# Transposed sums, norms on ScalarE, own feed-forward banks, and every second half step of one channel half weighed on GpSimd

## What was changed

- **Sums.** `sum_step` turns `prod` while it adds: eight transposing matmuls of 128 columns add to `pY`, which now has tokens on partitions. `skip_y` becomes four matmuls in the same layout, `out_y` and `turn_y` are gone, `residual1` reads `pY`, and the next batch's first `sum_step` waits for it.
- **GpSimd weighs** half 1 of every odd step, 16 of the 64 half steps. Their scans write to SBUF, `hid_sb`, two buffers; all others write to one PSUM bank `hid`, so a scan into it waits until the one before it in that bank has been weighed.
- **Banks.** `pX` and `Q` become `pF` (2), `pD` (2, decay) and `hid` (1). The feed-forward of batches 0 and 2 lies in `pF`, of 1 in `pD`, of 3 in both; the logarithm of `prep_ln` goes to the convolution's PSUM bank; the expert's second half moves from `pX` to `pA[:, 0]`, so `back1x` of a batch waits for the expert output of the one before.
- **Norms.** Both halves on ScalarE (scale `rstd`, bias `nmr` from two one-column operations, `shift`, on VectorE); the first `xn` and the last `y` of the expert and the feed-forward have both halves on VectorE.
- **Rounding** of all weights and both halves of `quant3` on ScalarE.
- **Small operations.** Two- and four-column ones are split into one-column ones with scalar operands; `factor4` becomes one of these; `am4`, `hs`, `rh`, `rk` get a copy for each batch.
- **Order.** The lists of TensorE, VectorE, ScalarE and GpSimd are written anew. Three `gate_up3`, one `expert_out` and one `stats3` move from behind the last scan to among the scans, `wmax_ctx` ahead of the first.

The core of the diff:

```diff
-        pY = psum("pY", [P, H, T])
-        pX = psum("pX", [P, 512])
+        pY = psum("pY", [P, JT, D])
         pA = psum("pA", [P, 2, 512])
-        Q = psum("Q", [P, 4, 512])
-        Qf = Q[:].rearrange("p k n -> p (k n)")
-
-        decay = Q[:, 0:2].rearrange("p h (n t) -> p h n t", n=SPS)
-        hid = Q[:, 2:4].rearrange("p h (n t) -> p h n t", n=SPS)
+        pF = psum("pF", [P, 2, 512])
+        pD = psum("pD", [P, 2, 512])
+        hid = psum("hid", [P, 512])[:]
+
+        decay = pD[:].rearrange("p h (n t) -> p h n t", n=SPS)
+
+        def ffn_pair(b, k):
+
+            return pD if b == 1 or b == NB - 1 and k else pF
+
+        def flat(pair):
+
+            return pair[:].rearrange("p k n -> p (k n)")
+
+        def pooled(s, h):
+
+            return h == 1 and s % 2 == 1
+
+        def count(g, h, by_pool):
+
+            return sum(pooled(u // H % STEPS, u % H) == by_pool for u in range(H * g + h))
 
         def turned_bank(b):
 
-            return pX[:] if b else pA[:, 0]
+            return pF[:, 0] if b else pA[:, 0]
...
-                    sp.wait_ge(S["weighed"], H * (g - 3))
+                    sp.wait_ge(S["weighed0"], count(g - 3, 0, False))
+                    sp.wait_ge(S["weighed1"], count(g - 3, 0, True))
...
-            def normalise(k, dst, src, b):
-
-                pool.wait_ge(S[f"rstd{k}"], b + 1)
-                pool.wait_ge(S[f"nm{k}"], b + 1)
-                pool.tensor_scalar(dst[:, 1], src[:, 1], nm[k][:], rstd[k][:, 1:2], ALU.add, ALU.mult).then_inc(S[READ_RSTD[k]], 1)
...
+            def weigh(b, s, h):
+
+                g = STEPS * b + s
+                pool.wait_ge(S["scanned"], H * g + h + 1)
+                if g >= 2:
+                    pool.wait_ge(S["summed"], g - 1)
+                pool.tensor_tensor(prod[:, s % 2, h].rearrange("p n t -> p (n t)"), hid_sb[:, count(g, h, True) % 2], bc[:, g % 4, 1],
+                                   ALU.mult).then_inc(S["weighed1"], 1)
...
+            drive_step(0, 2, 1); drive_step(0, 3, 0); drive_step(0, 3, 1); drive_step(0, 4, 0); weigh(0, 1, 1)
+            weigh(0, 3, 1); drive_step(0, 4, 1); drive_step(0, 5, 0); drive_step(0, 5, 1); drive_step(0, 6, 0)
...
-            def out_y(b):
-                act.wait_ge(S["y_skip"], b + 1)
-                if b > 0:
-                    act.wait_ge(S["y_turned"], b)
-                act.activation(y_sb[:], pY[:], ACT.Copy).then_inc(S["y_ready"], 1)
...
-                act.activation(q3[:, 0], y3[:, 0], ACT.Copy, scale=rc3[:, 0:1], bias=MAGIC).then_inc(S["q3a_ready"], 1)
+                for j in range(JT):
+                    act.activation(q3[:, j], y3[:, j], ACT.Copy, scale=rc3[:, j:j + 1], bias=MAGIC).then_inc(S["q3_ready"], 1)
...
+            def round_w2(h):
+                act.wait_ge(S["w1_rec"], 1)
+                act.wait_ge(S["qpad_zero"], 1)
+                act.activation(w2[:, h, 0:F], w2[:, h, 0:F], ACT.Copy, scale=w1r[:, FO + h:FO + h + 1], bias=MAGIC).then_inc(S["w2_round"], 1)
...
+            def normalise(k, dst, src, b):
+
+                act.wait_ge(S[f"nmr{k}"], JT * (b if k == 0 else b + 1))
+                for j in range(JT):
+                    act.activation(dst[:, j], src[:, j], ACT.Identity, scale=rstd[k][:, j:j + 1], bias=nmr[k][:, j:j + 1])\
+                       .then_inc(S[READ_RSTD[k]], 1)
...
-                pe.wait_ge(S["weighed"], H * (g + 1))
+                pe.wait_ge(S["weighed0"], count(g + 1, 0, False))
+                pe.wait_ge(S["weighed1"], count(g + 1, 0, True))
                 if s == 0 and b > 0:
-                    pe.wait_ge(S["y_ready"], b)
+                    pe.wait_ge(S["x1_ready"], b)
                 for n in range(SPS):
-                    ins = pe.matmul(pY[:], ident[:], prod[:, s % 2, :, n, :], start=(s == 0 and n == 0),
-                                    stop=False, skip_group_check=True)
+                    for h in range(H):
+                        for j in range(JT):
+                            ins = pe.matmul(pY[:, j, h * P:(h + 1) * P], prod[:, s % 2, h, n, j * P:(j + 1) * P], ident[:],
+                                            start=(s + n + h + j == 0), stop=False, is_transpose=True, skip_group_check=True)
                 ins.then_inc(S["summed"], 1)
 
             def skip_y(b):
 
                 for h in range(H):
-                    ins = pe.matmul(pY[:, h], cdiag[:, h, TAPS], u_t[:, b, h], start=False, stop=(h == H - 1), skip_group_check=True)
+                    for j in range(JT):
+                        ins = pe.matmul(pY[:, j, h * P:(h + 1) * P], u_t[:, b, h, j * P:(j + 1) * P], cdiag[:, h, TAPS],
+                                        start=False, stop=(h == H - 1), skip_group_check=True)
                 ins.then_inc(S["y_skip"], 1)
...
-                pe.wait_ge(S["x1_ready"], b + 1)
+                if b > 0:
+                    pe.wait_ge(S["t1_ready"], JT * b)
+                else:
+                    prep_banks_free(NB - 1)
...
-                elif b > 0:
-                    pe.wait_ge(S["t2_ready"], JT * (b - 1) + c + 1)
-                else:
-                    pe.wait_ge(S["weighed"], H * NB * STEPS)
+                if b == NB - 1:
+                    if j:
+                        pe.wait_ge(S["gf_ready"], 4 * b + c + 1)
+                elif j or c:
+                    pe.wait_ge(S["gf_ready"], 4 * b + 2 * j + c)
+                elif b == 0:
                     pe.wait_ge(S["w1_out"], 6)
+                    pe.wait_ge(S["w2_out"], 4)
+                    pe.wait_ge(S["wsb_out"], 4)
...
+            def shift(k, b):
+
+                dve.wait_ge(S[f"rstd{k}"], b + 1)
+                for j in range(JT):
+                    dve.tensor_scalar(nmr[k][:, j:j + 1], mv[k][:, j, 0:1], rstd[k][:, j:j + 1], -1.0, ALU.mult, ALU.mult)\
+                       .then_inc(S[f"nmr{k}"], 1)
...
             def scan(b, s, h):
-                u = H * (STEPS * b + s) + h
-                dve.wait_ge(S["decay_ready"], SPS * (u + 1))
-                dve.wait_ge(S["drive_ready"], u + 1)
-                if u >= 2:
-                    dve.wait_ge(S["weighed"], u - 1)
-                dve.tensor_tensor_scan(hid[:, h].rearrange("p n t -> p (n t)"),
+                g = STEPS * b + s
+                k = count(g, h, True)
+                dve.wait_ge(S["decay_ready"], SPS * (H * g + h + 1))
+                dve.wait_ge(S["drive_ready"], H * g + h + 1)
+                if not pooled(s, h):
+                    if count(g, h, False):
+                        dve.wait_ge(S["weighed0"], count(g, h, False))
+                elif k >= 2:
+                    dve.wait_ge(S["weighed1"], k - 1)
+                dve.tensor_tensor_scan(hid_sb[:, k % 2] if pooled(s, h) else hid,
                                        decay[:, h].rearrange("p n t -> p (n t)"),
                                        drive[:, s % 2, h].rearrange("p n t -> p (n t)"),
                                        0.0, ALU.mult, ALU.add).then_inc(S["scanned"], 1)
...
                 dve.wait_ge(S["scanned"], H * g + h + 1)
                 if g >= 2:
                     dve.wait_ge(S["summed"], g - 1)
-                dve.tensor_tensor(prod[:, s % 2, h].rearrange("p n t -> p (n t)"), hid[:, h].rearrange("p n t -> p (n t)"),
-                                  bc[:, g % 4, 1], ALU.mult).then_inc(S["weighed"], 1)
+                dve.tensor_tensor(prod[:, s % 2, h].rearrange("p n t -> p (n t)"), hid, bc[:, g % 4, 1], ALU.mult)\
+                   .then_inc(S["weighed0"], 1)
...
             def residual1(b):
-                dve.wait_ge(S["y_turned"], b + 1)
-                dve.tensor_tensor(x_sb[:, b], x_sb[:, b], pA[:, 0].rearrange("p (j d) -> p j d", j=JT), ALU.add).then_inc(S["x1_ready"], 1)
+                dve.wait_ge(S["y_skip"], b + 1)
+                dve.tensor_tensor(x_sb[:, b], x_sb[:, b], pY[:], ALU.add).then_inc(S["x1_ready"], 1)
...
-                dve.tensor_scalar(sc1[:, 0:2], am1[:, 0:2], XEPS, 1.0 / QMAX, ALU.max, ALU.mult).then_inc(S["sc1x_ready"], 1)
+                for j in range(JT):
+                    dve.tensor_scalar(sc1[:, j:j + 1], am1[:, j:j + 1], XEPS, 1.0 / QMAX, ALU.max, ALU.mult).then_inc(S["sc1x_ready"], 1)
...
-                dve.tensor_tensor(rk[:, j:j + 1], rh[:, j:j + 1], k3[:, b, j:j + 1], ALU.mult).then_inc(S["rk_ready"], 1)
+                dve.tensor_scalar(rk[:, b, j:j + 1], rh[:, b, j:j + 1], k3[:, b, j:j + 1], QMAX, ALU.mult, ALU.mult).then_inc(S["rk_ready"], 1)
```

517 lines of the change are left out of this document (241 added, 276 removed).

## The program it belongs to

```python
def attn(x):                       # a state-space block, 16 states per channel
    u = causal_conv(x, conv_w) + conv_b
    dt, B, C = split(u @ xproj_w.T)            # 128 + 16 + 16
    delta = softplus(dt @ dtproj_w.T + dtproj_b)
    A = -exp(A_log)
    # over time, for every channel d and state n:
    h = exp(delta * A) * h + delta * B * u
    y = sum over n of C * h
    return y + u * D_skip
def xattn(x, fside, ctx):          # per batch, int8 SmoothQuant linears
    gate, up = split(smooth_quant_linear(x, fside))
    return smooth_quant_linear(silu(gate) * up, ctx)
def ffn(x):                        # int8 quantised activations and weights, width 704
    gate, up = split(quant(x) @ quant(w_gate_up).T)
    return quant(silu(gate) * up) @ quant(w_down).T
x = x + attn(layernorm(x))
x = x + xattn(layernorm(x), fside, ctx)
x = x + ffn(layernorm(x))
```

## Baseline

| | |
|---|---|
| median of the runs | 250.36 us |
| the profiled execution | 251.69 us, its span 249.9 us |
| VectorE | busy 220.4 us, 88% of the span |
| TensorE matmuls | 168.8 us, 68% |
| ScalarE | 144.7 us, 58% |
| GpSimd | 144.6 us, 58% |
| mean granted TensorE clock | 0.888 |
| DMA | 23.23 MB, mean 93 GB/s |

### One profiled run, no edit

How to read it: one execution, slowest core, us unless ns; L and a number is a source line. 1 busy time by engine, 2 the same in 40 slices (tenths; PEclk the granted TensorE clock), 3 DMA queues, 4 the chain that set the end, 5 groups by cost and what they waited for, 6 DMA issues and landing times.

```text
span 249.9 us, 2858 instructions
## 1 busy us (share of the span) xinstructions
PE 168.8 (68%) x676; PEld 98.6 (39%) x676; DVE 220.4 (88%) x419; ACT 144.7 (58%) x307; POOL 144.6 (58%) x174
## 2 busy tenths in 40 slices
PE   0187498898485497867577479649878768729434
PEld 0155364464141344443423335234545446415232
DVE  2759989999999989989999999989899997894861
ACT  4018537965859375675566787346456886535151
POOL 3540898485456499457599564761484827551442
PEclk9999689999959769799999999776999997975957
DMA  6985643365353234352354644000000000000003
GB/s 179 341 298 104 230 135 109 110 138 116 84 127 113 98 114 138 127 129 77 90 155 148 152 98 129 0 0 0 1 3 1 21 0 0 25 0 0 0 0 126
DMA packets 15103, 23.23 MB, mean 93 GB/s; under 512 B 1136, under 2 KB 6640, under 8 KB 15088
## 3 DMA queue, kind: packets, MB, share of 16 engines
q1 hardware_dynamic: 13792, 21.92, 30.7%
q10 hardware_dynamic: 1296, 1.15, 1.4%
HBM read 21.88 MB, written 1.18 MB: 92 GB/s over the span
## 4 chain that ended last, share of the span: by engine, by line
DVE 35%; issue 22%; PE 19%; ACT 7%; POOL 7%; DMA 5%; SPq 2%; POOLq 0%; DVEq 0%; ACTq 0%
DVE Q L1043 8%; PE pY L741 6%; DVE prod L1054 6%; DMA fs_t<-w_in_t 5%; PE Q L229 3%; DVE am L980 3%; PE Q L893 3%; PE pA L708 2%; DVE w L1212 2%; POOL drive L354 2%; DVE tf L1219 2%; POOL w L384 2%; PE pX L229 2%; PE pA L229 1%; ACT Q L498 1%
## 5 line engine op out<-in xcount | busy, mean ns | idle before, releaser
L354 POOL TENSOR_TENSOR drive<-du,bc 128x512 f32<-128x512 f32 x64 | 79.9, 1272 | 31.2 <-DVE Q L1043 27.0
L741 PE MATMUL pY<-prod,ident 128*128 128x512 f32 x128 | 69.1, 678 | 12.7 <-DVE prod L1054 7.5
L1043 DVE TENSOR_TENSOR_SCAN Q<-Q,drive 128x512 f32<-128x512 f32 x64 | 75.1, 1212 | 0.8 <-ACT Q L498 0.8
L498 ACT ACTIVATE Q<-delta,negA 128x255 f32<-128x255 f32 x128 | 54.8, 470 | 24.9 <-DVE Q L1043 24.4
L1054 DVE TENSOR_TENSOR prod<-Q,bc 128x512 f32<-128x512 f32 x64 | 41.2, 674 | 0.9 <-PE pY L741 0.9
L741 PEld LDWEIGHTS pY<-prod,ident 128*128 128x128 f32 x128 | 25.5, 215 | 41.0 <-issue 27.9
L384 POOL TENSOR_TENSOR w<-w 128x352 f32<-128x352 f32 x16 | 15.4, 974 | 12.4 <-DVE w L1212 12.3
L229 PE MATMUL Q<-ident,w 128*128 128x128 f32 x48 | 10.1, 374 | 14.0 <-ACT w L597 14.0
L301 POOL TENSOR_SCALAR ve<-mv 128x2 f32<-128x2 f32 x12 | 3.9, 325 | 25.0 <-DVE mv L971 24.9
L1212 DVE TENSOR_TENSOR w<-Q,ws 128x704 f32<-128x704 f32 x16 | 13.6, 880 | 0.8 <-PE Q L877 0.5
L229 PEld LDWEIGHTS Q<-ident,w 128*128 128x128 f32 x48 | 7.6, 191 | 16.1 <-ACT w L597 15.8
(11 more groups left out here) (154 smaller groups left out, 330.3 us busy)
## 6 DMA issues: line engine op xcount, KB each, us to landing
bc<-bc_dram SPq DMA_DIRECT2D x32, 512.0 KB, 4.8
w<-w_gate_up SPq DMA_DIRECT2D x1, 1408.0 KB, 9.6
x_sb<-x SPq DMA_DIRECT2D x4, 256.0 KB, 3.6
fs_t<-w_in_t SPq DMA_DIRECT2D x1, 1024.0 KB, 12.4
out<-x_sb ACTq DMA_DIRECT2D x8, 128.0 KB, 1.8
w<-w_down SPq DMA_DIRECT2D x1, 704.0 KB, 11.0
ctx_t<-w_out_t SPq DMA_DIRECT2D x1, 512.0 KB, 12.7
xproj<-xproj_t SPq DMA_DIRECT2D x1, 160.0 KB, 3.0
```

What stands on the lines that cost most here:

```text
L354: pool.tensor_tensor(drive[:, s % 2, h], du[:, b, h].unsqueeze(1).to_broadcast([P, SPS, T]), bc[:, g % 4, 0].rearrange("p (n t) -> p n t", ...
L498: act.activation(decay[:, h, n, 1:T], delta[:, b, h, 1:T], ACT.Exp, scale=negA[:, h, k:k + 1]).then_inc(S["decay_ready"], 1)
L741: ins = pe.matmul(pY[:], ident[:], prod[:, s % 2, :, n, :], start=(s == 0 and n == 0), stop=False, skip_group_check=True)
L1043: dve.tensor_tensor_scan(hid[:, h].rearrange("p n t -> p (n t)"), decay[:, h].rearrange("p n t -> p (n t)"), drive[:, s % 2, h].rearrange( ...
```

## Timing with the edit

The edit saved 4.6% of the run time.

The changed kernel takes 238.83 us (median of four runs, 237.81 to 240.53), the kernel before 250.51 beside it; the ratio is 0.9539, 95% interval 0.9482 to 0.9596. The forecast was 239.3 us, range 233 to 247.

A forecast was written before the change was run, and what follows sets the result against it. VectorE was taken to bound the scan stage and most of what follows, the last feed-forward being a chain. 249.9 + 0.3 - 8.5 + 2.5 - 4.8 - 0.6 = 238.8, with 0.46 added 239.3 us; range 233.0 to 247.0.

The forecast's parts named there:

- What bounds the kernel: Scan stage: VectorE is busy 140.77 of 144.26 us, so its microseconds are the program's; net 8.5 us less work forecast.
- The 16 products: Scan stage: 16 products leave VectorE at 0.59 us each, 9.5 us; on GpSimd they take 1.27 each, 20.3 us.
- Neighbours that wait: Scan stage: 22 scans and products right behind what they wait for cost VectorE 0.12 us each, 2.6 us.
- The allowance of 2.5 us: Scan stage: 2.5 us added for drives, decays and sums that come late, bounds 0 and 7.
- rival (a): Scan stage: GpSimd's queue sets the pace, each moved product delaying the next scan by 1.27 us; 257.1 us; chance 0.08.
- Rival (b): Scan stage: each product on GpSimd blocks VectorE for its length through the shared SBUF port; 257.1 us; chance 0.02.
- The head: Ahead of the first scan: +0.3 us (0 to 2), as queued loads of `bc` cover the delay of `conv_first`.
- Behind the scans: From the last scan's start: VectorE's summed work falls 4.8 us, 59.9 to 55.1; the early residual is not credited.
- (c): Behind the last scan: the tail gains nothing, 59.9 us stays; total 244.1, or 247 with slow transposes; chance 0.2.
- (d): Behind the last scan: the chain leads, not VectorE's queue; 49.7 us, total 233.9, without the allowance 231.4; chance 0.12.
- The last feed-forward: Last 17.93 us, a chain of the last batch: loses the 0.5 us of `rk` and some overlap, -0.6 us.
- The 0.46: Whole kernel: 0.46 us added to every span, as the median 250.36 lay that far above the profiled span, 249.9.

## Afterwards

### Why the prediction held, step by step

**What bounds the kernel.** Right. In the scan stage VectorE's busy time fell by 8.7 us (forecast 8.5) and the stage by 6.7; behind it 1.92 us of added work cost 1.89, each piece in its place.

**The 16 products.** Right in price: 20.3 us on GpSimd, 113.09 us busy (forecast 113.3). Undone, they cost 14.7 and some 16 us: the forecast 9.5 on VectorE, and the rest for the port or for the waits.

**Neighbours that wait.** Mis-sized a little: 0.145 behind a scan and 0.23 behind a product where I took 0.12 for both.

**The allowance of 2.5 us.** Right in size (VectorE's idle time rose by 2.0), wrong in its ground. I wrote that GpSimd's lead of two steps, 27.0 us of waits, pays for late products. The kernel before has that lead and lost 17 us with the products alone. What holds the cost down is where each product stands in GpSimd's list; with ten of them later, the changed kernel took 266.37. So **rival (a)** was not a matter of GpSimd's busy time, as I had reasoned, and its 257.1 was no upper end: my price of at most 1.27 us for a product left out the late sums and loads and the way back through VectorE.

**Rival (b), the port.** It stays away from scans, as the row said; for VectorE's products from SBUF it is real.

**The head.** The failed term: +2.2 us in the profiled run for +0.3 (0 to 2). The step was that the loads of B and C, queued behind the weights, cover the delay of `conv_first`. They do cover the rows of B and C, but the same delay reaches the first scan by ScalarE's exponentials, and by VectorE's own work, which had 1.2 us of maxima added; the wait for `fs_t` that took it up before is gone. When x lands early the term is zero, as in three runs.

**Behind the scans.** The residual starts 5.7 us after the last scan's start (16.5 before), which is 4.5 after its end, where 5 to 8 were forecast, and indeed it was not to be credited:

```profile
167.51 1.20 DVE L1063 TENSOR_TENSOR_SCAN hid_sb<-pD,drive 128x512 f32<-128x512 f32 x1
...
173.19 0.69 DVE L1079 TENSOR_TENSOR x_sb<-x_sb,pY 128x512 f32<-128x512 f32 x1 [0.28 <-PE pY L758]
```

That is 10.8 us earlier than before, counted from the last scan, and the stage is 6.6 us shorter. VectorE's busy time there fell by 4.7, the forecast 4.8; the other 1.9 are idle time (8.7 before, 6.8 now), which I had left out. The stage is steady: in three more profiles whose lists behind the last scan are the same it took 52.86 and 52.90 with a granted clock of 0.92 and 53.34 with 0.88. That excludes rivals (c), 59.9, and (d), 49.7; the added operations speak against (d) too.

**The last feed-forward.** Mis-sized: the `rk` stall went,

```profile
L1258 DVE TENSOR_SCALAR rk<-rh,k x8: 203/214/215, 180.6 to 229.6; 128x1 f32<-128x1 f32 x8
```

(to be read beside the earlier trace rows), but the gain was eaten by TensorE's clock, granted 0.69 there after 0.77. With TensorE kept at work the stage took 17.23, which is the forecast -0.6 within 0.1.

**The sum.** 238.8 against a span of 238.7, in part by luck: the head lost 1.9 us more than forecast, and the stage behind the scans gave 1.8 more. Of the later runs of this kernel the spans were 235.3 to 237.9, so some 237 is its usual value. The 0.46 that I added to it was no overhead either: the profiled executions took 1.8 us more than their own spans (251.69 for 249.9, 240.53 for 238.7), and 0.46 was left only because the profiled execution of before was 1.3 us longer than the median. That the median came out within 0.5 us of the forecast is luck; that it lies in the forecast's range is not. VectorE's busy time fell by 13.4 us in all (220.4 to 207.0), where some 12 were to show that the mechanism is right.

### What to carry to other kernels

Work moved to a helper engine is paid for by its place in that engine's queue more than by its length: list who waits for its result, who waits for the buffers that it frees, and what stands behind it, and follow the wait back to the engine that was relieved. An idle lead of the helper doesn't tell that there is room; the same 16 products cost 27.4 us more when ten of them stood one to three drives later. In a stage that is a chain, look at TensorE's granted clock: matmuls that compute nothing, put where TensorE waits, gave 1.5 to 1.9 us.

### What the runs showed that I had not expected

- TensorE has less to do in the scan stage (91.16 us busy for 106.25), and its granted clock fell from 0.89 to 0.79. Eight accumulating transposes take 1.04 us at the upper level and 1.9 at the lower (73.46 to 75.40 us, clock 0.50), the four passes of before 1.8 to 1.9 at the upper.
- A VectorE product with both inputs in SBUF lasts 681 to 1821 ns beside GpSimd; with one input in PSUM 660 to 693.
- Twice the products on GpSimd left both engines idle: 132.36 and 123.09 us busy in a stage of 152.47.
